# Second-layer weights and token rows stored in DRAM expert by expert and block by block, so that two large loads move short runs

## What was changed

The host stores w2 with the expert as the outermost axis in place of the partition, and the x rows with the block of 128 tokens outermost. The same bytes go to the same SBUF places, by the same queues in the same order. In DRAM, one partition's part of the eight experts' w2 was one run of 16 KB and is eight runs of 2 KB; one partition's part of the x rows was one run of 16 KB and is sixteen of 1 KB. The shared expert's part is a run of 2 KB in both.

```diff
-            sp.dma_start(w2_shared[:, :], w2[:, E, :]).then_inc(shared_w2_loaded, 16)
-            sp.dma_start(acc[:, :, :], xrows).then_inc(xrows_loaded, 16)
+            sp.dma_start(w2_shared[:, :], w2[E]).then_inc(shared_w2_loaded, 16)
+            sp.dma_start(acc[:, :, :], xrows.rearrange("j p d -> p j d")).then_inc(xrows_loaded, 16)
...
-            pool.dma_start(w2_in, w2[:, 0:E, :]).then_inc(w2_loaded, 16)
+            pool.dma_start(w2_in, w2[0:E].rearrange("e p x -> p e x")).then_inc(w2_loaded, 16)
...
-    w2 = np.ascontiguousarray(np.stack([halves(a) for a in second], axis=1))
+    w2 = np.ascontiguousarray(np.stack([halves(a) for a in second], axis=0))
...
-              "xrows_dram": np.ascontiguousarray(rows.reshape(NC, CT, P, D).transpose(2, 1, 0, 3)).reshape(P, J, D),
+              "xrows_dram": np.ascontiguousarray(rows.reshape(NC, CT, P, D).transpose(1, 0, 2, 3)).reshape(J, P, D),
```

## The program it belongs to

```
u = mu @ W_dec + b_dec                 # (2, 257, 30), made from cond_512
c = x @ (u[:, :256] @ V) + u[:, 256] @ V          # x is (2, 1024, 256)
logits = c @ gate_w.T;  idx = top2(logits + lb_bias)
w = sigmoid(logits[idx]);  w = w / (sum(w) + 1e-6)
moe = sum over the two chosen experts of w * (relu(c @ w1[e].T)**2 @ w2[e].T)
shared = relu(c @ cfc.T)**2 @ cproj.T
return x + moe + shared                # 8 experts, all matrices 256 x 256, float32
```

## Where the time went without the edit

| what | value |
|---|---|
| profiled execution, its span | 138.02 us, 136.1 us |
| TensorE busy | 112.1 us (82%) |
| mean DMA rate, packets | 230 GB/s, 22587 |
| w2 load (2048 KB): GpSimd issues it at, takes, to landing | 26.67 us, 0.56 us, 9.9 us |
| SyncE issues the six piece writes | 26.11 us to 34.74 us (8.63 us) |
| SyncE issues the seven table loads | 37.25 us to 40.60 us |
| TensorE idle before `first_layer(0)`, released by the table load | 3.14 us, to 43.82 us |
| first `second_layer` matmul starts at | 48.86 us |
| x-row load (2048 KB): issued at, to landing | 41.12 us, 9.9 us |
| last TensorE work | about 114 us |

### Profiler output for the unedited kernel

One profiled execution on the slowest core, in us unless ns is written; L12 is line 12 of the kernel. 1 busy time (PEld: TensorE's weight loads), 2 busy tenths in 40 slices (PEclk: granted clock), 3 DMA queues, 4 the chain that ended last, 5 costly groups with the idle time before them and its releaser, 6 DMA issues.

```text
span 136.1 us, 2590 instructions
## 1 busy us (share of the span) xinstructions
PE 112.1 (82%) x843; PEld 82.8 (61%) x844; DVE 61.1 (45%) x128; ACT 48.7 (36%) x86; POOL 60.7 (45%) x65
## 2 busy tenths in 40 slices
PE   0599679896781999999999999999999999997000
PEld 0144357454231576668888888888888888886000
DVE  3300216748920453558242423232345760699961
ACT  4000024233961346665555555555135544000000
POOL 8300000503887787775001775000067877838740
PEclk9999999999999559999999999999999999999955
DMA  3999999499879953578684667533317888856771
GB/s 66 387 412 416 406 409 412 185 313 405 328 208 294 368 205 106 140 185 151 186 221 126 201 192 234 164 125 117 114 45 213 267 257 262 259 174 167 206 216 67
DMA packets 22587, 31.33 MB, mean 230 GB/s; under 512 B 7536, under 2 KB 18416, under 8 KB 22320
## 3 DMA queue, kind: packets, MB, share of 16 engines
q1 hardware_dynamic: 12672, 15.89, 34.0%
q0 software_dynamic: 2672, 8.33, 20.8%
q10 hardware_dynamic: 7232, 6.95, 15.7%
HBM read 18.45 MB, written 11.47 MB: 220 GB/s over the span
## 4 chain that ended last, share of the span: by engine, by line
PE 59%; DMA 22%; SPq 6%; POOL 4%; issue 3%; ACT 2%; POOLq 1%; DVE 1%; ACTq 0%; DVEq 0%
PE y_ps L617 35%; DMA x_cols<-xT_dram 9%; PE z_ps L601 6%; PE z_ps L604 5%; DMA vw_pieces<-vw_pieces_sb 4%; POOL fin L391 4%; PE sh_ps L507 4%; DMA expert_rows<-y_sb 4%; SPq L297 3%; DMA w_minor<-vw_pieces 3%; DMA fin<-expert_rows,slot_i 2%; SPq L315 2%; PE z_ps L483 1%; PE y_ps L483 1%; PE route_ps L521 1%
## 5 line engine op out<-in xcount | busy, mean ns | idle before, releaser
L617 PE MATMUL y_ps<-wdec_region,squares 128*128 x212 | 52.0, 390 | 0.0
L391 POOL DMA_INDIRECT fin<-expert_rows,slot_i x32 | 30.7, 961 | 36.6 <-DMA expert_rows<-y_sb 27.8
L617 PEld LDWEIGHTS y_ps<-wdec_region,squares 128*128 128x128 f32 x212 | 39.0, 194 | 4.4
L870 DVE SCALAR_TENSOR_TENSOR squares<-z_ps,relus 128x512 f32<-128x512 f32 (+1 forms) x27 | 18.4, 680 | 33.9 <-ACT relus L708 33.9
L380 POOL DMA_INDIRECT t_sorted<-t_pieces,slot_i x24 | 24.1, 1005 | 12.3 <-issue 7.0
L708 ACT ACTIVATE relus<-z_ps 128x512 f32<-128x512 f32 (+1 forms) x27 | 15.9, 590 | 17.8 <-ACT y_sb L715 9.9
L715 ACT ACTIVATE y_sb<-y_ps 128x512 f32<-128x512 f32 (+1 forms) x27 | 15.9, 589 | 17.7 <-PE y_ps L617 17.6
L601 PE MATMUL z_ps<-xt,w_major 128*128 128x128 bf16 x106 | 16.4, 228 | 3.1 <-DMA w_minor<-vw_pieces 3.1
L604 PE MATMUL z_ps<-xt,w_minor 96*128 96x128 bf16 x106 | 16.5, 228 | 0.0
L601 PEld LDWEIGHTS z_ps<-xt,w_major 128*128 x106 | 10.5, 100 | 8.4 <-issue 7.5
L419 PE MATMUL sh_ps<-wdec_region,mu_sb 128*32 128x257 f32 x120 | 9.8, 471 | 5.3 <-DVE mu_sb L754 4.7
(11 more groups left out here) (128 smaller groups left out, 103.5 us busy)
## 6 DMA issues: line engine op xcount, KB each, us to landing
expert_rows<-y_sb ACTq DMA_DIRECT2D x25, 256.0 KB, 2.7
wdec_region<-wdec_dram SPq DMA_DIRECT2D x7, 514.0 KB, 6.5
x_cols<-xT_dram SPq DMA_DIRECT2D x4, 512.0 KB, 11.4
w_sb<-w_dram SPq DMA_DIRECT2D x4, 512.0 KB, 13.9
wdec_region<-w_dram POOLq DMA_DIRECT2D x1, 2048.0 KB, 9.9
w_sb<-xrows_dram SPq DMA_DIRECT2D x1, 2048.0 KB, 9.9
out_dram<-fin SPq DMA_DIRECT2D x16, 128.0 KB, 2.7
t_sorted<-xs POOLq DMA_DIRECT2D x1, 736.0 KB, 3.7
```

The lines of the kernel that those rows point to most:

```text
L391: nc.gpsimd.indirect_dma_start(out=fin[:, j, c, :], out_offset=None, in_=y_dram[g], in_offset=bass.IndirectOffsetOnAxis(ap=slot_i[:, c, j: ...
L617: last = mm(y_ps[:, n % 2, t * D:(t + 1) * D], squares[:, n % HRING, t, k * P:(k + 1) * P], w2_in[:, bass.ds(e, 1), k * D:(k + 1) * D].rea ...
L870: stt(squares[:, n % HRING, 0:count, :], z_ps[:, at_:at_ + count, 0:KD * P], 0.0, relus[:, n % 2, 0:count, :], ALU.max, ALU.mult).then_inc ...
```

## On the chip

Slower: a run takes 1.8% more time than it did.

The kernel after the change took 141.67 us (median of 10 runs, 139.34 to 141.95), the kernel before 139.48 us beside it: the ratio is 1.0175 (95% interval 1.0098 to 1.0253). The forecast was 133.7 us, with a range of 131.3 to 137.2. The profiled execution after took 140.64 us with a span of 138.7 us, against 138.02 and 136.1.

A forecast was written before the change was run, and what follows sets the result against it. It took TensorE as the bound from 43.8 to about 114 us, after 3.1 us idle. Table loads 2.5 us sooner plus some 2.5 us from the clock, together about 5 us, gave 133.7 us, range 131.3 to 137.2.

The forecast's parts named there:

- the w2 load held up the write: Before the first layer: w2 holds the DMA engines (GpSimd's queue 78.6% of their time) while the piece write takes 5.92 us.
- the time forecast for a fast write: SyncE's table loads start at 34.74 us in place of 37.25, 2.5 us sooner, with the piece write landing in about 3 us.
- the wait was eight turns of one 16 KB packet each: Piece write: eight 512-byte runs per engine, each waiting for a 16 KB w2 packet, make most of the 5.92 us.
- a turn becomes an eighth as long: Piece write beside the w2 load: with 2 KB runs each turn shrinks to an eighth, landing the write in about 3 us.
- the w2 load may end "a microsecond or two later" at no cost: The w2 load may end that much later, but isn't needed until the first second-layer matmul.
- the clock would give some 2.5 us back: TensorE's first work: idle time of about 0.6 us might avoid the 0.50 clock over at least 6 us, saving some 2.5 us.
- GpSimd's issue could be the trouble: Rival: issuing 1,024 runs, not 128, takes several microseconds, delaying w2 and scatters: about 140 us; no chance of its own given.
- the x rows' short runs cost nothing: The x-row load: its rows aren't needed until 95 us, so short runs should add no time.

## Review

### Why the prediction was wrong

**The main cause.** The kernel got 1.75% slower mainly because the load of all experts' w2 got slower, and a small write that the first-layer tables wait for lands only about when that load is over. (SyncE writes the tables' pieces to DRAM in six such writes of 64 KB and then loads them back.) Storing w2 expert by expert put a partition's eight 2 KB runs 256 KB apart. From 31 to 37 us the DMA engines stayed as busy (0.95 of their time, 0.97 before) but moved 295 GB/s in place of 385; the last w2 packet ended at 39.25 us in place of 36.19. The piece write issued at 31.6 us landed at 39.9 us in place of 37.2, the table loads started 2.7 us later, and TensorE began its first layer at 46.28 us in place of 43.82, which is the added time nearly to the last tenth. In all seven traces with the pieces on time and w2 beside them, that write landed between 0.04 us ahead of and 1.04 us behind the last w2 packet.

How much of the time each part of the change costs is less sure. Restoring the x rows while keeping the new w2 left a ratio of 1.0119 (1.0063 to 1.0176). Keeping 2 KB runs but laying them side by side brought the rate back to 380 GB/s and the ratio to 1.0048 (1.0006 to 1.0089). These intervals overlap, and the spans of the two profiled executions are alike (138.4 and 138.5 us): the place of the runs is shown as the cause of the lower rate, and the times only point the same way.

**That the w2 load held up the write: right.** With the w2 load issued only behind the piece writes, these took 1.5 us at the median (7.7 with the change alone), and the table loads started at 34.86 us, within 0.12 us of the time forecast for a fast write. The kernel gained nothing by it (1.0173 against the kernel before): w2 then met the table loads, the last of which took 8.09 us in place of 3.46.

**That the wait was eight turns of one 16 KB packet each: wrong, and the step that failed first.** The forecast took the 5.92 us for eight alternations, so that shorter packets would shorten it to about 3 us; it became 8.26 us. Three earlier writes stood in the same queue: at 31 us 128 of their 384 packets were done. At one packet for one, 24 turns for each engine were still to come, not eight. Before the change the w2 load simply ended first, after eight packets an engine, and the rest of the pieces, some 500 packets, went through in the next microsecond. What ended the wait was the end of the w2 load, and the forecast had no term for that. After the change w2 had 32 packets for each engine, and the write still landed just behind it; from 31 to 33 us 73 w2 packets went and only 2 pieces, and why the pieces got no turn there is not shown. The Trainium skill, "DMA: Bandwidth & Descriptors" (Queues, rings and completion order), says that an engine goes round its queues a packet at a time. The 114 w2 packets and 114 piece packets that went between 31 and 36 us before the change agree; the 296 and 155 after the change do not, though from 35 to 37 us it was 159 and 142.

**That a turn becomes an eighth as long: wrong.** The load cut its 2 KB runs into packets of two: 512 of 4 KB, 159 ns each against 611, a quarter. The Trainium skill, "DMA: Bandwidth & Descriptors" (SWDGE vs HWDGE vs iDMA), gives 4096 B as the preferred limit of a packet that GpSimd makes; the 4 KB packets here agree, while the clears of two DRAM regions, from the same queue, went in packets of 5.9 and 7.7 KB, and w2 itself in 16 KB before.

**That the w2 load may end "a microsecond or two later" at no cost: wrong.** It ended 3.06 us later, and since the write lands about with it, that delay was on the chain. The delay was mis-sized too: by the median packet it would have been small (512 packets of 159 ns over 16 engines are 5.1 us, 128 of 619 ns 4.95 us). The mean packet took 200 ns, because a tenth of them took over 240 and the longest 1.6 us. Long packets came with the distance of 256 KB: a mean of 196 to 200 ns in four traces with it, 163 to 166 in three with the runs side by side, 172 with the runs 260 KB apart. Most of them stand at the start of the load: the first 64 packets averaged 344 to 390 ns in the four traces and 179 to 197 in the others. The Trainium skill, "DMA: Bandwidth & Descriptors" (Latency and other measured facts), reports copies between DRAM tensors that slow down when the rows of neighbouring partitions lie a large power of two apart, 512 KiB and more, and recover with 4 KiB of padding. Here it is the runs of one partition that lie 256 KB apart, and the direction agrees (200 ns, and 172 with 4 KB of padding). Why DRAM answers so, and why mostly at the start, was not measured.

**That the clock would give some 2.5 us back: not reached.** TensorE's idle time grew from 3.1 to 5.3 us in place of shrinking to 0.6, and it was granted 0.50, the level of 1.2 GHz, for the first 7.0 us of its work, as for 6.7 us before. From the first layer to the end of the span both kernels took 92.3 to 92.4 us.

**That GpSimd's issue could be the trouble: wrong as a rival.** It took 0.93 us for the 1,024 runs, 0.56 us before.

**That the x rows' short runs cost nothing: open.** With only the x rows changed the medians were 138.87 and 138.91 us, but the ratio was 1.0082 (1.0025 to 1.0138), slower beyond its interval. In its trace the piece write was late (8.05 us) before the x-row load was issued: three 16 KB packets of w2, one behind the other, ended at 38.90 us when all others had ended by 36.76. Nothing behind that was longer. So the old layout of w2 can have such a late write too, and the 5.92 us of the single trace before is no fixed property of it.

What stays open: how the loss divides between the addresses, the short runs of w2 (1.0119 against 1.0048, intervals that just overlap) and the x rows, and what makes a single engine late in some executions.

### What to carry to other kernels

Before shortening a transfer's runs to let a small transfer pass, count all the packets of the small one's queue up to its last, and compare with the packets of the large one: here it was 24 for each engine against 8, so the wait ended with the load, and only a load that ends sooner would have helped. The count alone promises nothing: after the change it was 24 against 32, and the small write still landed just behind the load. A new order of an array in DRAM is two changes, the length of the runs and the distance between them; look at GB/s beside the DMA share in the stretch, and if the share stays and the rate falls, try a few KB of padding or the old neighbourhood. Moving a load away from one transfer of a round trip helps only if the other leg is clear of it as well: here the 8 us moved from the write to the read.

### What the runs showed of the hardware

A w2 load of the same 2 MB, in the same 4 KB packets, ran beside the same traffic at 380 GB/s in all with a partition's runs side by side, 363 GB/s with them 260 KB apart, and 317 or 295 GB/s with them 256 KB apart, with the DMA engines 0.95 to 1.00 busy each time. A busy share near 1 thus didn't tell a full rate from a slow one. The slow packets were mostly the first: 64 of them averaged 344 to 390 ns at 256 KB, and 179 to 197 ns otherwise. A load's end can hang on a few late packets: with 16 KB packets, 125 of one execution's 128 had ended by 36.76 us and the last at 38.90, and the piece write landed at 39.91.
